# An attention and MLP stage: the ninth depthwise tap goes to ScalarE and GpSimd, the gate taps to ScalarE, and TensorE's fp32 products stand together

**Profile.** One profiled execution on the slowest core, in us unless ns is written; L12 is line 12 of the kernel. 1 busy time (PEld: TensorE's weight loads), 2 busy tenths in 40 slices (PEclk: granted clock), 3 DMA queues, 4 the chain that ended last, 5 costly groups with the idle time before them and its releaser, 6 DMA issues. The chain is left out here.

```text
span 3214.7 us, 33051 instructions; the slowest of 8 cores (3204.4 to 3214.7 us)
## 1 busy us (share of the span) xinstructions
PE 2535.1 (79%) x7904; PEld 1167.7 (36%) x7904; DVE 2771.0 (86%) x3243; ACT 2405.2 (75%) x3384; POOL 2261.4 (70%) x1541
## 2 busy tenths in 40 slices
PE   7999997389999977886765888777677877777868
PEld 3544554144445442222221222333113344444322
DVE  5899999689999926998895998999679999899968
ACT  5999998156666646997776889887678899999733
POOL 5889998145545546988765676899447899998643
PEclk9999998599999998997776999999789989899979
DMA  3222220334444424663324451001720234442148
GB/s 102 74 74 76 77 79 26 78 97 99 112 111 102 100 61 117 175 168 100 110 78 86 79 72 28 13 14 33 184 45 7 72 87 90 88 90 44 35 115 218
DMA packets 204382, 274.73 MB, mean 85 GB/s; under 512 B 45725, under 2 KB 95517, under 8 KB 202050
## 3 DMA queue, kind: packets, MB, share of 16 engines
q1 hardware_dynamic: 204194, 272.62, 34.6%
HBM read 166.94 MB, written 105.61 MB: 85 GB/s over the span
## 5 line engine op out<-in xcount | busy, mean ns | idle before, releaser
L2196 POOL TENSOR_TENSOR d_hc<-d_h,d_hc 128x512 f32<-128x512 f32 (+2 forms) x384 | 624.6, 1630 | 208.8 <-DVE d_h L2261 183.5
L2261 DVE TENSOR_TENSOR_SCAN d_h<-d_da,d_h,d_b_ps 128x512 f32<-128x512 f32 x526 | 649.9, 1267 | 8.1 <-issue 1.4
L2473 PE MATMUL d_y_ps<-d_hc,d_ident 128*128 128x256 f32 (+1 forms) x1280 | 494.9, 513 | 46.7 <-POOL d_hc L2196 46.1
L2331 ACT ACTIVATE d_da<-d_dt,d_zero,d_a 128x512 f32<-128x512 f32 x544 | 402.0, 804 | 0.4
L299 POOL TENSOR_TENSOR a_qk<-a_qk,a_prod 128x512 f32<-128x512 f32 x264 | 336.3, 1274 | 49.4 <-ACT a_prod L530 30.4
L2243 DVE TENSOR_TENSOR d_b_ps<-d_b_ps,d_du 128x1024 f32<-128x1024 f32 x272 | 328.7, 1209 | 23.3 <-POOL d_du L2171 16.2
L2342 ACT COPY d_hc<-d_c_ps 128x512 f32<-128x512 f32 (+2 forms) x320 | 239.7, 749 | 112.5 <-PE d_c_ps L2433 110.8
L2473 PEld LDWEIGHTS d_y_ps<-d_hc,d_ident 128*128 128x128 f32 x1280 | 248.4, 206 | 198.0 <-issue 104.9
L349 DVE SCALAR_TENSOR_TENSOR a_acc_ps<-a_raw,a_wdw,a_acc_ps 128x512 f32<-128x512 f32 x462 | 309.6, 746 | 0.0
L956 POOL TENSOR_TENSOR b_hid_low<-b_hid,b_hid_high 128x512 fp32r<-128x512 f32 x96 | 122.4, 1276 | 263.9 <-ACT b_hid L1075 263.8
L2171 POOL TENSOR_TENSOR d_du<-d_dt,d_u 128x512 f32<-128x512 f32 x176 | 248.6, 1412 | 83.0 <-ACT d_dt L2321 58.4
(11 more groups left out here) (234 smaller groups left out, 5517.7 us busy)
## 6 DMA issues: line engine op xcount, KB each, us to landing
d_bt<-dts_turned SPq DMA_DIRECT2D x64, 512.0 KB, 6.9
b_raw<-v SPq DMA_DIRECT2D x64, 288.0 KB, 5.7
a_x_in<-in_x SPq DMA_DIRECT2D x32, 384.0 KB, 3.8
x<-a_x SPq DMA_DIRECT2D x32, 384.0 KB, 3.0
v<-a_v_raw SPq DMA_DIRECT2D x32, 384.0 KB, 4.4
b_x<-x SPq DMA_DIRECT2D x32, 384.0 KB, 4.8
x<-b_x SPq DMA_DIRECT2D x32, 384.0 KB, 3.3
y<-b_y SPq DMA_DIRECT2D x32, 384.0 KB, 3.0
```

The source lines that it names most:

```text
L2196: nc.gpsimd.tensor_tensor(c, states, c, ALU.mult).then_inc(hc_ready, 1)
L2261: nc.vector.tensor_tensor_scan(x.run(h[x.p][:, n]), x.run(da_of(x, n)), x.run(bt_of(x)[:, n - BY_DVE] if by_pool else b_ps[:, n]), initial ...
L2331: nc.scalar.activation(da_of(x, n), dt[x.n % DT_DEPTH][:], ACT.Exp, scale=a[:, o:o + 1], bias=zero[:, 0:1]).then_inc(da_ready, 1)
L2473: last = nc.tensor.matmul(out, ident[:], hc_of(x)[:, state], start=(state == 0 and not (x.o and x.columns)), stop=(state == STATES - 1))
```

**Old kernel.**

- time, median of 3 runs: 3215.44 us (3214.09 to 3216.78)
- the profiled execution: 3216.51 us, its span 3214.7 us (core 1)
- spans of the 8 cores: 3204.4 to 3214.7 us
- busy, share of the span: VectorE 86%, TensorE 79%, ScalarE 75%, GpSimd 70%
- DMA: 274.73 MB, mean 85 GB/s
- VectorE's ninth and other taps (line 1036): first at 598.6 us, last at 1133.0 us

**Reference program.**

```python
v = conv2d(v_raw, w_dw, padding=1, groups=C)          # 3x3 depthwise, nine taps
out = conv2d(einsum('bhcd,bhdn->bhcn', attn, v), w_proj)   # folded into one matrix mt
x2 = x1 + out                                        # x1 = layernorm(x)
y = layernorm(x3, g2, b2)                            # x3 = x2, tokens by channels, C = 192
y = gelu(y @ w_fc1.T + b_fc1)                        # 192 -> 384
y = gelu(y @ w_fc2.T + b_fc2)                        # 384 -> 192
gate = sigmoid(conv2d(y4, w_sa, b_sa, padding=1))    # its nine taps per pixel are formed here
```

**Modification.** VectorE now runs eight taps (16 passes), the eighth writing SBUF. ScalarE multiplies the ninth tap's window by its weights into a new buffer v_prod, and GpSimd adds that to v; the attention product waits for this sum. The copy of the gate taps goes from VectorE to ScalarE. ScalarE's step now forms the standard deviation ahead of the Gelus, GpSimd's has the sum of x2 ahead of the first low part. TensorE's step begins with attention and variance, then come all MLP products, then the mean and the gate taps, so that the fp32 products of one turn's end and the next turn's start are adjacent.

```diff
@@ -726,7 +726,7 @@
             sems.append(nc.alloc_semaphore("b_" + name))
             return sems[-1]
 
-        VTAPS, IN_DMAS = 18, 3
+        VTAPS, IN_DMAS = 16, 3
 
         mean_w = sb("mean_w", [P, P])
         ln_gb = sb("ln_gb", [P, 2, 2])
@@ -746,6 +746,7 @@
         wdw = sb("wdw", [P, 6, 9])
         raw = [sb(f"raw{p}", [P, 2, ROWS + 2, WW + 2]) for p in range(2)]
         v = [sb(f"v{p}", [P, 2, ROWS, WW]) for p in range(2)]
+        v_prod = sb("v_prod", [P, 2, ROWS, WW])
         x2 = [sb(f"x2{p}", [P, 2, NPX]) for p in range(2)]
         xn = [sb(f"xn{p}", [P, 2, NPX]) for p in range(2)]
         xg = [sb(f"xg{p}", [P, 2, NPX]) for p in range(2)]
@@ -778,6 +779,8 @@
         y_stored = [sem(f"y_stored{p}") for p in range(2)]
         taps_stored = [sem(f"taps_stored{p}") for p in range(2)]
         conv_seq = sem("conv_seq")
+        prod_ready = sem("prod_ready")
+        v_ready = sem("v_ready")
         bias_ready = sem("bias_ready")
         w1_folded = sem("w1_folded")
         x2_summed = sem("x2_summed")
@@ -956,13 +959,23 @@
                 nc.gpsimd.tensor_tensor(hid_low[k.p][:, t], hid[k.p][:, t], hid_high[k.p][:, t].bitcast(FP32),
                                         ALU.subtract).then_inc(h_split, 1)
 
+            def add_prod(k):
+                if not k.is_real:
+                    return
+                pool.wait_ge(conv_seq, (k.q + 1) * VTAPS)
+                pool.wait_ge(prod_ready, k.q + 1)
+                nc.gpsimd.tensor_tensor(v[k.p][:], v[k.p][:], v_prod[:], ALU.add).then_inc(v_ready, 1)
+
             def step(k):
+                if k.is_first:
+                    add_prod(k)
                 if k.back(1).is_real:
                     sum_squares(k.back(1))
+                if k.is_real:
+                    sum_x2(k)
                 if k.back(2).is_real:
                     split_hid_low(k.back(2), 0)
-                if k.is_real:
-                    sum_x2(k)
+                add_prod(k.back(-1))
                 for t in (1, 2):
                     if k.back(2).is_real:
                         split_hid_low(k.back(2), t)
@@ -1031,32 +1044,24 @@
                             dve.wait_ge(xv_loaded[k.p], (k.pairs + 1) * IN_DMAS * DMA)
                             ins = nc.vector.tensor_scalar(acc_ps[h][:], window, w, None, ALU.mult)
                         else:
-                            if t == 8 and k.q >= 2:
+                            if t == 7 and k.q >= 2:
                                 dve.wait_ge(o_ready, k.q - 1)
-                            ins = nc.vector.scalar_tensor_tensor(v[k.p][:, h] if t == 8 else acc_ps[h][:], window, w,
+                            ins = nc.vector.scalar_tensor_tensor(v[k.p][:, h] if t == 7 else acc_ps[h][:], window, w,
                                                                  acc_ps[h][:], ALU.mult, ALU.add)
                         ins.then_inc(conv_seq, 1)
 
-            def copy_taps(k):
-
-                dve.wait_ge(taps_ready, k.q + 1)
-                dve.wait_ge(taps_stored[k.p], k.pairs * DMA)
-                nc.vector.tensor_copy(taps[k.p][:], taps_ps).then_inc(taps_copied, 1)
-
             def step(k):
                 if k.is_first:
-                    conv(k, 0, 9)
+                    conv(k, 0, 8)
                 if k.back(1).is_real:
                     center(k.back(1))
-                if k.back(5).is_real:
-                    copy_taps(k.back(5))
                 conv(k.back(-1), 0, 4)
                 if k.is_real:
                     add_x1(k)
-                conv(k.back(-1), 4, 6)
+                conv(k.back(-1), 4, 7)
                 if k.back(1).is_real:
                     normalize(k.back(1))
-                conv(k.back(-1), 6, 9)
+                conv(k.back(-1), 7, 8)
 
             turns(dve, step)
 
@@ -1103,18 +1108,39 @@
                 act.wait_ge(y_ready, k.q * 2 + h + 1)
                 nc.scalar.activation(y[k.p][:, h], y_ps, ACT.Gelu, bias=b2[:, h:h + 1]).then_inc(y_gelu, 1)
 
+            def copy_taps(k):
+
+                act.wait_ge(taps_ready, k.q + 1)
+                act.wait_ge(taps_stored[k.p], k.pairs * DMA)
+                nc.scalar.copy(taps[k.p][:], taps_ps).then_inc(taps_copied, 1)
+
+            def times_tap(k):
+                if not k.is_real:
+                    return
+                act.wait_ge(xv_loaded[k.p], (k.pairs + 1) * IN_DMAS * DMA)
+                act.wait_ge(v_ready, k.q)
+                dy, dx = TAPS[8]
+                for h in range(2):
+                    last = nc.scalar.activation(v_prod[:, h], raw[k.p][:, h, dy:dy + ROWS, dx:dx + WW], ACT.Identity,
+                                                scale=wdw[:, 4 + h, 8:9], bias=consts[:, 1:2])
+                last.then_inc(prod_ready, 1)
+
             def step(k):
                 late, old, now = k.back(3), k.back(2), k.back(1)
+                if k.is_first:
+                    times_tap(k)
+                if k.back(5).is_real:
+                    copy_taps(k.back(5))
                 if now.is_real:
                     square(now)
+                times_tap(k.back(-1))
+                if now.is_real:
+                    deviation(now)
+                    nc.scalar.preload_act_table_set("gelu_and_others")
                 if late.is_real:
                     gelu_y(late, 0)
                 if old.is_real:
                     gelu_h(old, 0)
-                if now.is_real:
-                    deviation(now)
-                    nc.scalar.preload_act_table_set("gelu_and_others")
-                if old.is_real:
                     gelu_h(old, 1)
                 if late.is_real:
                     gelu_y(late, 1)
@@ -1164,7 +1190,7 @@
 
                 pe.wait_ge(mt_loaded, (k.b + 1) * DMA)
 
-                pe.wait_ge(conv_seq, (k.q + 1) * VTAPS)
+                pe.wait_ge(v_ready, k.q + 1)
                 pe.wait_ge(x2_ready, k.q)
                 for o in range(2):
                     for h in range(2):
@@ -1194,15 +1220,14 @@
 
             def step(k):
                 late, old = k.back(3), k.back(2)
+                if k.is_real:
+                    attend(k)
+                if k.back(1).is_real:
+                    variance(k.back(1))
                 if late.is_real:
                     fc2(late, 0)
-                if k.is_real:
-                    attend(k)
                 if old.is_real:
                     fc1(old, 0)
-                if k.back(1).is_real:
-                    variance(k.back(1))
-                if old.is_real:
                     fc1(old, 1)
                 if late.is_real:
                     fc2(late, 1)
```

**Outcome.** Run time stayed within half a per cent, up by 0.31%.

The changed kernel takes 3227.7 us against 3216.6 us for the kernel before, a ratio of 1.0031 with a 95% interval of 1.0017 to 1.0044: slower by 0.3%, where a gain of 0.3% was forecast. The times are medians of all runs of a kernel, a few of them in a slower state that the kernel before shows too; leaving those out lowers a median by at most 2.4 us, and the ratios do without them. In the profiled execution (3227.51 us) the cores span 3204.9 to 3225.7 us; before it was 3204.4 to 3214.7 us.

The account below looks back on a forecast made before the run. The prediction took a two-turn loop through GpSimd's ordered list as the bound: 10.3 + 14.2 + 8.7, with hand-offs 33.3 us, 16.65 a turn. Saving 0.3 us in 32 turns, 9.6 less one or two, gave 3207 us, range 3192 to 3223.

Parts of the forecast that it names:

- a chain over two turns: Loop through TensorE, VectorE and GpSimd: 10.3, 14.2 and 8.7 us, with hand-offs 33.3 us, or 16.65 a turn.
- VectorE's turn 14.2 us: Chain term: centring and the whole VectorE turn, put at 14.2 us.
- GpSimd 8.4 us (forecast 8.7): Chain term on GpSimd: new sum, two low parts, low part of xg and sum of squares, 8.7 us.
- the 0.23 us of an MLP product: TensorE: each MLP product put at 0.23 us; variance and 21 of them take 5.77 us.
- TensorE's work was put at 15.2 us a turn: TensorE's own work per turn, claimed as about 15.2 us.
- The variance, the 36 MLP products behind it and the mean: Chain term on TensorE: 9.2 + 1.1 = 10.3 us.
- the forecast saving: Stage of 32 turns: 0.3 us saved a turn, 9.6 us, less one or two at the stage's start.
- One or two us were allowed for the first sum: Stage's start: the first attention product waits for the GpSimd sum, taking one or two us off the saving.
- placing the fp32 products together saves nothing at a border: TensorE's order: adjacent fp32 products save nothing, as products take 0.23 us each with no visible cost at a border.
- the loop that held VectorE's normalisation up: Old loop through Gelu, low part, MLP products, attention and deviation; VectorE waits about 0.9 us a turn for the deviation.
- The route to a slower kernel: Each hand-off of the chain, or the sum, costs some tenths more: 17.2 us a turn, 3224 us; slower 0.17.

**Why the prediction was wrong.**

**Main cause.** The kernel is slower because of the ninth tap's sum on GpSimd. With the new orders and the copy moved, but the ninth tap left on VectorE, the kernel takes 3187.2 us; with the tap moved too it takes 3227.7 us. With all of the change in place and only the sum cut from 2.4 to 0.3 us it takes 3185.3 us, with turns of 15.8 us and the clock at 1.00. The sum stands between VectorE's last tap and the attention product, and ahead of the rest of GpSimd's list for the turn: two low parts for the second MLP product, the low part of xg (the normalised input of the MLP), and the sum of squares on which the variance waits. It costs in two ways: the chain is longer than TensorE's work (16.5 us a turn against 15.8), and the wait that it leaves in front of every second variance lowers TensorE's clock.

**The chain was right at full clock.** The prediction forecast a chain over two turns (mean, centring, VectorE's turn, sum, low parts, sum of squares, variance) of 33.3 us, 16.65 a turn against 16.93 before. At full clock the trace shows 33.0 us, 16.5 a turn. The terms: VectorE's turn 14.2 us as forecast, GpSimd 8.4 us (forecast 8.7), and the 0.23 us of an MLP product unchanged. One figure beside the chain was misread: TensorE's work was put at 15.2 us a turn, but the trace of the kernel before gives a turn of 16.93 us less TensorE's wait of 1.1 us (19.2 us in 17 turns), which is 15.8 us, and the kernel with the sum cut runs at just that. The sum of the forecast doesn't use it.

**The failed step: full clock was taken for granted.** The variance, the 36 MLP products behind it and the mean were put into the chain at 10.3 us, from rows at a granted clock of 1.00, and no price was set for the new wait ahead of them. In the changed kernel TensorE runs 6.4 us of plain fp32 products and then idles 1.5 us, and behind some of these waits, eight of 13 on a typical core, the clock falls to 0.50 for 3.4 us while the variance and the first MLP products run. Each such stretch costs 1.6 us, and eight cost 13 us, where the forecast saving was 9.6 us. The cores of the one profiled execution bear it out: the last 27 turns take 450.4 us on the core with three stretches and 458.2 to 458.4 us on those with eight; before they took 457.2. The fp32 products standing together are not the cause by themselves: with the same grouping and no such wait (with the new orders alone, with the copy moved as well, and with the sum cut) the clock is 1.00 through the steady turns. By an estimate from these numbers, 3227.7 less 13, the kernel would stand near 3215 us without the stretches, level with the kernel before and still above the forecast 3207; the start, the first turns and the end of the stage (below) took 6.6 us more.

**Two cores lost more.** In the profiled execution cores 2 and 3 ran at 0.81 from 925 to 1084 us, with turns of 18.1 us; core 3 became the slowest, with 541.5 us for the 31 turns against 533.4 at the median. The result doesn't hang on it: core 6, which stayed off that level, spans 3224.5 us, 1.2 us less than core 3. No core of the kernel before shows this level in the stage. What sets it off was not tested; with the sum cut, TensorE was busy for 399 of 400 us on every core and none showed it.

**The start and the end were left small.** One or two us were allowed for the first sum; the start grew by 1.2. The first four turns, in which both kernels run in part at 0.50, were not priced either: they grew by 2.4 us, from 72.1 to 74.5. The end of the stage was not priced: it grew by 3.0 us, as the variance stands ahead of all MLP products and TensorE waits 3.6 us for it once no attention product fills the time. With the variance put back there the end was shorter by only 1.8 us. The medians over the cores: start +1.2, turns +3.6, end +3.0, and +7.3 us for the whole stage (medians do not add up exactly). The rest of the program is no longer than it was (median 2597 us, before 2600); the slowest core decides the time, and the kernel is 11 us slower.

**The orders were worth more than they were credited with.** The prediction said that placing the fp32 products together saves nothing at a border, and the border indeed costs nothing. But it weighed the orders only together with the tap. Alone, with all nine taps and the copy left on VectorE, they bring the kernel to 3193.8 us: they take the second MLP product and the Gelus out of the loop that held VectorE's normalisation up, and VectorE then runs without a pause at 16.0 us a turn. With the tap and the copy moved, but TensorE's and ScalarE's orders as before, it takes 3314.8 us, with turns of 20.3 us.

**The forecast of the other side.** The route to a slower kernel was seen as dearer hand-offs in the chain (17.2 us a turn, 3224 us). The size came out near that by luck, for the mechanism was another: the hand-offs were as cheap as forecast, and the clock fell.

**The clock beside the wait.** On the six cores that stayed off the level of 0.81, between 700 and 1130 us, each fall to 0.50 stands right behind a wait of TensorE, in about every second or fourth turn. The Trainium skill, page "TensorE: Matmul & The Clock Gate", section "HAM oscillation — how this bites in real kernels", describes a kernel in which waits between groups of matmuls make the clock fall and rise in every round of the loop; the trace agrees in that the clock falls behind waits of TensorE and rises again, here in some rounds only. On two cores of one die the rows show 0.81, and no run here shows what caused it. The same page of the Trainium skill, section "Seeing it yourself", names a peak-current limit of 13/16 for a die on which a third core starts dense matmuls; the level agrees, the whole die does not.

**What to carry to other kernels.**

Work that leaves the fullest engine must not come back in front of it: before moving a step to an engine with idle time, list what stands behind it in that engine's order and what waits for that, and close the loop, also over two turns. When a change leaves TensorE a wait where it had none, price the products behind that wait at the lower clock as well. And split such a change: the orders and the copy were worth 29 us together, and the one moved tap hid that.

**What the runs showed of the hardware.**

- A wait of 1.5 us behind 6.4 us of plain fp32 products was enough for 3.4 us at half clock, though not each time (on the six cores that stayed off the level of 0.81: 3, 6, 8, 8, 8 and 8 stretches in about 13 such waits). None of the six waits of 1.34 to 1.45 us on core 4 was followed by a fall, nor was a wait of 0.4 us ahead of attention (with the orders changed alone) or the 1.1 us a turn that the kernel before waited behind the mean and the gate taps. Waits of 2.3 us ahead of the variance (with the sum done twice) were followed by a fall in about every second turn, waits of 3.0 us behind the mean and the gate taps (with the work moved and the old orders) in nearly every turn.
- TensorE was busy for 399 of 400 us on all 8 cores at a granted clock of 1.00 with these products (with the sum cut, and with the copy moved but not the tap).
- Two of the four cores of a die were at 0.81 for 159 us while the other two were not (cores 2 and 3 of the changed kernel).
- A change of order between plain fp32 and fp32r products costs nothing that the trace shows: in the kernel before, the variance with 21 MLP products behind it takes 5.77 us, 0.23 us for each of these.
